# A decoder layer with two attentions and routed experts: work reordered in the first and last turns of both attentions

## What was changed

Four places of the programs are touched. In the self attention's first turns `normal_x` goes near the top of the turn after weighing, and `statistics` to its end. Near its end (`it.rep == B - 1`) the weighing of the last group and the four `spread` calls go ahead of the add of the projected output; in the other turns the order is unchanged or `weigh(it, 3)` goes ahead of the statistics. In the cross attention the product of output weight and gate leaves the "pro" turn and is spread over the "first" turn. In the "last" turn the scores of steps 2 and 3 are issued earlier, and the layouts and scatters of quarter 2 come after the last normalise, before those of quarter 3.

```diff
@@ self attention, VectorE
                 if cur:
                     weigh(it, 0)
+                if it.rep == 0:
+                    dve.wait_ge(rstd_done, 2)
+                    normal_x(it, 2)
...
+                if it.rep == B - 1:
+                    weigh(it, 3)
+                    for g in range(4):
+                        spread(it, 1, g)
                 if out:
                     bank = it.filled(dve, "wproj")
                     xp = x_sb[:, it.at(1, -2), 0:DX]
                     dve.wait_ge(xg_done, it.at(1, -1))
                     nc.vector.tensor_tensor(xp, xp, bank[:, 0:DX], ALU.add).then_inc(x_added, 1)
-                if rows and it.rep < B:
+                if rows and it.rep < B - 1:
                     for g in range(4):
                         spread(it, 1, g)
-                if 0 <= it.rep <= 1:
-                    dve.wait_ge(x_in[it.rep + 2], 16)
-                    statistics(*x_parts[it.rep + 2], 2, 12 + 6 * it.rep)
-                if cur:
+                if cur and it.rep != B - 1:
                     weigh(it, 3)
-                if it.m is None and it.rep <= 0:
-                    dve.wait_ge(rstd_done, it.rep + 2)
+                if it.rep == -1:
+                    dve.wait_ge(rstd_done, 1)
                     normal_x(it, 2)
...
+                if 0 <= it.rep <= 1:
+                    dve.wait_ge(x_in[it.rep + 2], 16)
+                    statistics(*x_parts[it.rep + 2], 2, 12 + 6 * it.rep)
@@ self attention, GpSimd
+                if cur:
+                    scale_rows(it, 3)
                 if 0 <= it.rep <= 1:
                     x_rstd(it.rep + 2)
-                if cur:
-                    scale_rows(it, 3)
@@ cross attention, ring order
-            "pro": [*next_turn, *columns.JOBS],
-            "first": [n for n in mid if n not in last_turn],
+            "pro": list(next_turn),
+            "first": ["q2", "q3", "wT0", "wT1", "trA0", "trB0", "k2", "k3", "wG0", "AV0", "wT2", "wT3", "xT", "v01", "v11", "cT",
+                      "wG1"] + mid[mid.index("trA1"):],
@@ cross attention, TensorE
-                if it.kind == "first":
-                    pe.wait_ge(sh.cw_done, 4)
                 if it.cur:
                     project_T(it, "q", 2)
                     project_T(it, "q", 3)
+                if it.kind == "first":
+                    pe.wait_ge(late_in, 16)
+                    turn_weight(it, 0)
+                    turn_weight(it, 1)
...
                     project_T(it, "k", 3)
+                    if it.kind == "first":
+                        columns.multiply(pe, start(pe, it, "wG0"), 0).then_inc(ring_filled, 1)
                     attend(it, 0)
+                    if it.kind == "first":
+                        turn_weight(it, 2)
+                        turn_weight(it, 3)
+                    if it.kind == "last":
+                        scores(it, 2)
                 if it.prev:
                     project_out(it, 1)
...
                     project_v(it, 0, 1)
+                    if it.kind == "last":
+                        scores(it, 3)
                     project_v(it, 1, 1)
                 if it.nxt:
                     turn_in(it, "c", c_sb, c_in)
+                if it.kind == "first":
+                    columns.multiply(pe, start(pe, it, "wG1"), 1).then_inc(ring_filled, 1)
...
-                if it.kind == "pro":
-                    for i in range(2):
-                        for n in (2 * i, 2 * i + 1):
-                            columns.turn(pe, start(pe, it, f"wT{n}"), n).then_inc(ring_filled, 1)
-                        columns.multiply(pe, start(pe, it, f"wG{i}"), i).then_inc(ring_filled, 1)
@@ cross attention, ScalarE ("last": expo 2 up, send 2 down; "first": the columns' copies)
+                    if it.kind == "last":
+                        expo(it, 2)
                     take_v(it, 0, 1)
                     take_v(it, 1, 1)
...
-                    send(it, 2)
+                    if it.kind != "last":
+                        send(it, 2)
...
+                if it.kind == "last":
+                    send(it, 2)
                 send(it, 3)
@@ cross attention, VectorE
+                if it.kind == "last":
+                    softmax_in(it, 2)
                 if it.prev:
                     add_out(it, 1)
                 if it.prev and it.kind != "tail":
                     router_stats(it)
+                if it.kind == "last":
+                    sums(it, 2)
...
+                if it.kind == "last":
+                    softmax_in(it, 3)
                 if it.prev and it.kind != "tail":
                     router_rows(it)
                 if it.cur:
                     take_out(it, 1)
@@ cross attention, GpSimd
-                    for n in to_send(it, t):
-                        dispatch.scatter(pool, n + 1, n % 3, xs_dram[0])
+                    for quarter in ((), (2, 3))[t == 3] if it.kind == "last" and t >= 2 else (t,):
+                        for n in to_send(it, quarter):
+                            dispatch.scatter(pool, n + 1, n % 3, xs_dram[0])
```

More of the change, by code:

```diff
@@ L1563, in project_out @@
                     pe.wait_ge(columns.done, 2)
+                    pe.wait_ge(sh.cw_done, 4)
                 last = three(bank[:, 0:DX], [((oT_hi[u][:, k, :], oT_lo[u][:, k, :]), weight(3, k, 0, DX)) for k in range(KO)])
@@ L1567, in project_out, with turn_weight @@
                 last.then_inc(ring_filled, 1)
+            def turn_weight(it, n):
+                columns.turn(pe, start(pe, it, f"wT{n}"), n).then_inc(ring_filled, 1)
             for it in turns(pe, PAIRS, 2, 0, LATE):
@@ L1596, in _ @@
                     turn_in(it, "c", c_sb, c_in)
+                if it.kind == "first":
+                    columns.multiply(pe, start(pe, it, "wG1"), 1).then_inc(ring_filled, 1)
                 if it.cur:
-                    scores(it, 2)
+                    if it.kind != "last":
+                        scores(it, 2)
                     turn_rows(it, 1)
@@ L1605, in _ @@
                     attend(it, 1)
-                    scores(it, 3)
+                    if it.kind != "last":
+                        scores(it, 3)
                 if it.cur:
@@ L1675, in _ @@
                     take_q(it, 3)
+                if it.kind == "first":
+                    for n in range(2):
+                        columns.take_turn(act, filled(act, it, f"wT{n}"), n)
                 if it.prev:
@@ L1686, in _ @@
                     expo(it, 1)
+                    if it.kind == "first":
+                        columns.take_hi(act, filled(act, it, "wG0"), 0)
                     take_out(it, 0)
+                    if it.kind == "first":
+                        for n in range(2, 4):
+                            columns.take_turn(act, filled(act, it, f"wT{n}"), n)
                     send(it, 1)
@@ L1698, in _ @@
                     sh.split_cross_hi(act, 3)
+                if it.kind == "first":
+                    columns.take_hi(act, filled(act, it, "wG1"), 1)
                 if it.cur:
                     take_turn(it, 1)
-                    expo(it, 2)
+                    if it.kind != "last":
+                        expo(it, 2)
                 if it.nxt:
@@ L1852, in _ @@
                     sums(it, 1)
+                    if it.kind == "first":
+                        columns.take_lo(dve, filled(dve, it, "wG0"), 0)
                     take_out(it, 0)
@@ L1866, in _ @@
                     take_in(it, "c", cT_hi_done, cT_done)
-                if it.cur:
+                if it.kind == "first":
+                    columns.take_lo(dve, filled(dve, it, "wG1"), 1)
+                if it.cur and it.kind != "last":
                     softmax_in(it, 2)
@@ L1884, in _ @@
                     sh.split_cross_lo(dve, 3)
-                    for i in range(2):
-                        columns.take_lo(dve, filled(dve, it, f"wG{i}"), i)
                 if it.cur:
```

## What the kernel has to compute

```python
def attn(x, w_attn, w_proj, ln_w):               # 16 query heads, 8 key/value heads, causal, gated
    qkvg = x @ w_attn
    q, k = rope(q), rope(k)
    logits = 2 * log(abs(q k^T / 8) + 1e-30) + log_G[:, :, :, None] - log_G[:, :, None, :]
    a = where(mask, exp(logits - max(logits)), 0)
    y = (a @ v) / (sum(a) + 1e-6)
    y = (y - mean(y)) / sqrt(var(y) + 1e-9) * ln_w   # over each head's 64 columns
    return y @ w_proj

def xattn(query, ctx, w_q, w_k, w_v, w_o):       # 16 heads of 64
    return softmax(q k^T / 8) v @ w_o

def ffn(x, gate_w, w1, w2):                      # 8 experts, the best 2 of each row
    top_logits, top_idx = top_k(x @ gate_w, 2)
    return sum over the 2 of softmax(top_logits) * (silu(x @ w1[e]) @ w2[e])

x = x + attn(layernorm(x), ...)
x = x + xattn(layernorm(x), ctx, ...)
x = x + ffn(layernorm(x), ...)
```

## The kernel as it stood

| what | value |
| --- | --- |
| median of 3 runs | 1599.21 us |
| profiled execution | 1601.11 us, its span 1599.4 us |
| TensorE busy | 1518.2 us, 95% |
| VectorE busy | 1141.2 us, 71% |
| ScalarE busy | 932.1 us, 58% |
| GpSimd busy | 825.8 us, 52% |
| mean granted clock of TensorE | 0.976 of full speed |

### Its profile

How to read it: one execution, slowest core, us unless ns; L and a number is a source line. 1 busy time by engine, 2 the same in 40 slices (tenths; PEclk the granted TensorE clock), 3 DMA queues, 4 the chain that set the end, 5 groups by cost and what they waited for, 6 DMA issues and landing times. The chain is left out here.

```text
span 1599.4 us, 39554 instructions
## 1 busy us (share of the span) xinstructions
PE 1518.2 (95%) x12472; PEld 1398.4 (87%) x12473; DVE 1141.2 (71%) x2730; ACT 932.1 (58%) x2277; POOL 825.8 (52%) x766
## 2 busy tenths in 40 slices
PE   6799999999999999799999999999899888999995
PEld 5799999999999999788999999898799767899994
DVE  7788888887888887567777777778877765333553
ACT  4577777777777777444444444444356666755552
POOL 4588888787888888312222222222236664732221
PEclk9899999999999999889999999999999989999998
DMA  5211111111111112120000000000001432422553
GB/s 159 94 64 47 46 46 51 56 54 46 46 46 46 46 47 77 34 87 8 8 7 7 7 7 7 7 13 8 8 28 48 129 113 68 140 80 64 164 176 130
DMA packets 67431, 92.73 MB, mean 58 GB/s; under 512 B 7579, under 2 KB 56095, under 8 KB 67361
## 3 DMA queue, kind: packets, MB, share of 16 engines
q1 hardware_dynamic: 57664, 72.55, 15.3%
q0 software_dynamic: 6816, 16.86, 2.9%
q10 hardware_dynamic: 2880, 2.43, 0.5%
HBM read 59.67 MB, written 33.97 MB: 59 GB/s over the span
## 5 line engine op out<-in xcount | busy, mean ns | idle before, releaser
L1897 POOL TENSOR_TENSOR p<-p,rden 128x512 f32<-128x512 f32 x128 | 130.5, 1041 | 345.6 <-DVE rden L1753 345.5
L1241 POOL TENSOR_TENSOR t<-t 128x384 f32<-128x384 f32 x128 | 152.0, 1197 | 42.9 <-DVE t L1029 42.5
L2319 POOL DMA_INDIRECT ys_dram<-y_out,idx_at x78 | 77.9, 999 | 152.7 <-ACT y_out L2171 137.2
L2243 DVE TENSOR_TENSOR hT_lo<-ring,hT_hi 128x512 fp32r<-128x512 f32 x78 | 53.9, 691 | 143.1 <-ACT hT_hi L2159 139.7
L1641 ACT COPY pT<-ring 128x512 f32<-128x512 f32 x128 | 68.9, 589 | 110.1 <-PE ring L1543 109.7
L743 PE MATMUL ring<-wa_lo,xT_hi 128*128 128x384 f32 (+2 forms) x320 | 126.2, 394 | 5.6 <-ACT qkT L910 3.0
L775 PEld LDWEIGHTS ring<-v,aT 128*128 128x128 f32 x1024 | 123.4, 192 | 2.8 <-issue 1.6
L775 PE MATMUL ring<-v,aT 128*128 128x65 f32 x1024 | 122.3, 273 | 1.7 <-ACT aT L889 1.1
L1247 POOL TENSOR_TENSOR f_sb<-var_y,pow_half 128x8 f32<-128x8 f32 x64 | 114.5, 1788 | 8.8 <-DVE var_y L1059 8.6
L1631 ACT ACTIVATE p<-p 128x512 f32<-128x512 f32 x128 | 81.1, 634 | 63.2 <-DVE p L1742 62.3
L744 PE MATMUL ring<-wa_hi,xT_lo 128*128 128x384 f32 (+2 forms) x320 | 114.8, 359 | 0.0
(11 more groups left out here) (261 smaller groups left out, 5315.9 us busy)
## 6 DMA issues: line engine op xcount, KB each, us to landing
gate_all<-gate_dram SPq DMA_DIRECT2D x32, 512.0 KB, 4.3
in<-xs_dram SPq DMA_DIRECT2D x78, 129.0 KB, 2.1
xs_dram<-zero_row SPq DMA_DIRECT2D x26, 258.0 KB, 4.5
pair<-ys_dram SPq DMA_DIRECT2D x20, 256.0 KB, 3.1
in<-in_ctx SPq DMA_DIRECT2D x16, 256.0 KB, 2.7
w_raw<-in_w SPq DMA_DIRECT2D x8, 512.0 KB, 6.2
xs_dram<-zero_row SPq DMA_DIRECT2D x26, 129.0 KB, 4.8
raw<-in_w SPq DMA_DIRECT2D x1, 3072.0 KB, 11.1
```

The lines of the kernel that those rows point to most:

```text
L1241: nc.gpsimd.tensor_tensor(t1[j][:], t1[j][:], t2[j][:], ALU.add).then_inc(rope_added, 1)
L1897: nc.gpsimd.tensor_tensor(p_sb[i][:], p_sb[i][:], rden[:, i, :].rearrange("p (h o) -> p h o", o=1).to_broadcast([P, 4, P]), ALU.mult).then ...
```

## On the chip

About level: a run takes 0.46% less time than it did.

The kernel takes 1590.82 us in the median of five runs (1586.57 to 1593.26), against 1598.4 us (1596.69 to 1599.4) before. The ratio is 0.9954 with a 95% interval of 0.9937 to 0.997, a saving of about 7.4 us. The profiled execution took 1590.82 us, its span 1589.1 us; TensorE's mean granted clock is 0.98 (0.976 before).

What follows compares the result with a forecast made beforehand. The prediction took TensorE, busy 95% of the span, plus its few waits to bound the kernel. Gains of 5 + 2 + 4 + 0.5 = 11.5 us led from 1599.2 to about 1588 us, range 1582 to 1594.

Steps and rivals of the forecast that it cites:

- The product: Block of output weight times gate, 682.2 to 691.3: its work fills gaps in the first pair's turn; gain 4 us.
- The rival that the product would stall the turn: First pair's turn: 6 us of product work stalls it through the shared ring; with two other losses 1604 us; slower 0.02.
- The end of the self attention: TensorE's 3.08 us wait for normalised outputs: four spreads moved ahead of an add start about 2 us earlier; gain 2 us.
- The opening: Self attention's second turn: normalising before the statistics removes TensorE's 5.77 us wait for normalised rows; gain 5 us.
- about 1 us comes back: Self attention's opening: the low part of xT queues behind the statistics, returning about 1 us of the removed wait.
- The last pair's turn: Scores moved up take 5 us off TensorE's path, but the experts' first rows come no sooner; gain about 0 to 1 us.
- GpSimd's last scatter: Last pair's turn: eight scatters behind the last normalise, ending near 1288 instead of 1286.1 us, set the experts' first rows.

## Afterwards

### Why the total fell into the forecast range, and why three of its four terms missed

The kernel went from 1598.4 to 1590.82 us (ratio 0.9954, 0.9937 to 0.997), where 1588 us were forecast, in a range of 1582 to 1594. That the total came this near is in part luck: three of the four terms missed, and their errors went opposite ways. **The main cause is one part: the product of the cross attention's output weight and the gate weight, moved out of a block of its own into the first pair's turn.** With that part alone the kernel took 1591.72 us beside 1596.45 us (ratio 0.9967, 0.9955 to 0.998); with everything else and the product back in its block it took 1596.25 us beside 1598.21 us (ratio 0.9996, 0.9975 to 1.0016, no gain that is clear of the noise). The forecast took the time to be TensorE's work plus its few waits, and priced a slow clock in the product's block alone. In the two traces TensorE's idle time stayed the same (81.2 us before, 80.7 us after), and its busy time fell by 9.8 us with the same number of matmuls, so what was gained in total is clock. The four terms, as they were forecast and as they came:

**The product: forecast 4 us, measured 5.7 us.** The mechanism was right and the term too small. Before, the block (four groups of transposes and two products) stood between the first projections and the first scores, from 682.21 to 691.27 us, 9.06 us, with waits of 0.87 and 0.82 us for ScalarE's copies and its second product at half clock:

```profile
668.93 1.06 PE L1493 MATMUL ring<-ident,in 128*128 128x128 f32 x8 [1.71 <-PEq L2341]
...
682.21 1.03 PE L297 MATMUL ring<-ident,raw 128*128 128x128 f32 x8
...
687.78 3.55 PE L308 MATMUL ring<-gate_sb,raw 128*128 128x8 f32 x16 [0.82 <-ACT raw L301]
691.27 2.08 PE L1533 MATMUL score<-kT,qT 64*128 64x128 f32 x16
...
722.77 1.16 PE L1533 MATMUL score<-kT,qT 64*128 64x128 f32 x16
```

The same places in the kernel after, where the scores follow the projections at once:

```profile
663.00 1.06 PE L1501 MATMUL ring<-ident,in 128*128 128x128 f32 x8 [1.70 <-PEq L2384]
...
673.77 1.16 PE L1541 MATMUL score<-kT,qT 64*128 64x128 f32 x16
...
708.61 1.16 PE L1541 MATMUL score<-kT,qT 64*128 64x128 f32 x16
```

The forecast took the block's slow clock into account, but not that of the turn behind it, whose granted clock was 0.50 from 690 to 696 us: the first 16 score matmuls took 2.08 us there and 1.16 us after. The account: 9.06 us of block gone, and 3.34 us more for the first pair's turn (34.84 in place of 31.50 us), 5.72 us in all. The turn took up work of about 5.8 us by its durations in the kernel after (four groups of transposes of a little over 1 us a pair, two products of 1.85 us) and grew by only 3.3 us; the rest is clock. Of the 5.7 us, 1.2 us are idle time (1.69 us in the block before, 0.48 us in the turn after) and 4.5 us are shorter busy time. The other traces agree: block and turn took 40.56 and 40.67 us in the two kernels with the block, and the turn with the product in it 34.8 to 34.9 us in all six without it. The rival that the product would stall the turn did not come true.

The stretch from the first projections on shrank by 8.2 us between the two profiled executions, but 2.5 us of this are the projections ahead of the block (10.77 in place of 13.28 us, at a granted clock of 0.59 from 672 to 678 us). They are not the product's: with the block put back they took 10.62 us at full clock, and in one kernel without a block they took 12.25 us, with a clock of 0.72 from 666 to 672 us. Why TensorE lost its clock within the block is argued and not separated: its two waits are short, and in the kernel after the granted clock was 1.00 from 642 to 708 us although TensorE waited 2.22, 1.21, 1.56 and 1.70 us for other work in that time. The Trainium skill, "TensorE: Matmul & The Clock Gate", section "What's actually happening", says that "the default state is throttled, and activity releases the throttle", with 1.2 and 2.4 GHz as its two levels. The trace before agrees: the product's 16 matmuls took 1.92 us at full clock and 3.55 us at half, and behind the block TensorE was busy without a gap from 690 to 696 us at a granted clock of 0.50 and had full clock again from 702 us on.

**The end of the self attention: forecast 2 us, measured 3.1 us in the two traces and 2.3 us in the mean of eight.** Right in mechanism and nearly in size, though the times do not settle it. VectorE's four sums of squares no longer stand behind an add that waits for TensorE, and the waits for normalised outputs there fall from 4.7 us (1.04, 3.08 and 0.63) to 3.4 us (2.22 and 1.21). The rest is clock, which does not follow from the change alone: from 648 to 660 us the granted clock was 1.00 in the kernel after, but in two of the other four traces with this part TensorE ran at 0.50 to 0.53 for 6 us there. With this part undone alone the kernel took 1593.75 us beside 1596.45 us (ratio 0.9976, 0.9962 to 0.999, against 0.9937 to 0.997 for the whole change), and the waits of 1.04 and 2.64 us were back.

**The opening: forecast 5 us, measured 0.5 us by the ninth turn in the two traces, and 1.6 us in the mean of eight.** The step that failed is "about 1 us comes back": that only this much returns when the low part of the transposed rows queues behind VectorE's statistics. The wait of 5.77 us did go, and TensorE was 5.8 us ahead at the next turn. Two short waits (0.56 and 1.29 us, the second for the low part of the transposed rows, behind the first statistics) and a stretch at a clock of 0.67 left 4.1 us of it at the turn after. There VectorE set the pace: its second statistics, 18 sequences, and what follows them, 8.6 us in all (69.96 to 78.56 us), have to be done ahead of the next low part in either order, and it came to that part at 78.56 us where it had come at 79.65 us before, 1.1 us earlier for a TensorE that was 4 us earlier. TensorE waited 4.48 us for it (1.07 us before), half clock followed (0.64 from 80 to 84 us), and the lead at the next turn was -0.5 us. The forecast named one return of about 1 us, and no second one behind a set of statistics more than twice as long as the first (8 sequences, which before began at 39.46 us and not at 39.80, where the row that the forecast read is cut off). How much comes back depends on the clock: in three of the five traces with the new order the granted clock was 0.84 to 0.86 from 50 to 60 us, VectorE's second statistics began earlier, and the ninth turn began 3.2 us ahead of the old order's mean; in the two with 0.67 it began 0.1 us ahead and 1.5 us behind. With the old opening restored alone the kernel took 1588.0 us beside 1598.21 us (ratio 0.9934, 0.9908 to 0.9959), so the times show neither a gain nor a loss by it, and rule out the 5 us.

**The last pair's turn: forecast 0 to 1 us gained, measured 2.8 us lost.** Here the mechanism itself was wrong. The forecast had the experts held back by GpSimd's last scatter, near 1288 us. It placed GpSimd's own work well: the last normalise ended 31.5 us after the turn's first scores, as forecast, and the last scatter was issued 42.2 us after them, where 42 us were forecast (1288 less 1245.95). But the experts did not hang on it: in the trace after that scatter is issued by 1274.2 us and the experts start at 1282.2 us, behind TensorE's own work. What cost the time was ScalarE, as its timeline in the kernel after shows:

```profile
1263.60 0.81 ACT L521 ACTIVATE raw<-x_sb,e_shift,e_rstd 128x512 f32<-128x512 f32 x1
...
1267.57 0.81 ACT L521 ACTIVATE raw<-x_sb,e_shift,e_rstd 128x512 f32<-128x512 f32 x1 [2.89 <-DMA xs_dram<-raw,b_send_at]
...
1268.56 1.99 ACT L267 CAST w_second<-raw 128x1024 fp32r<-128x1024 f32 x2
1270.45 1.06 ACT L1663 COPY pT<-ring 128x512 f32<-128x512 f32 x2
```

and GpSimd's:

```profile
1261.41 2.04 POOL L1939 TENSOR_TENSOR p<-p,rden 128x512 f32<-128x512 f32 x2 [4.92 <-DVE rden L1786]
1263.61 1.06 POOL L533 DMA_INDIRECT xs_dram<-raw,b_send_at  x1 [0.17 <-issue]
```

There are three send buffers and now four layouts in a row. The fourth has to wait for the first one's scatters, which GpSimd issues only after the last normalise; behind it ScalarE still casts two weights (1.99 us), and only then copies the transposed probabilities, which TensorE had ready at about 1264.4 us. TensorE stood idle for 7.28 us (1.27 us at that copy before) and then ran at half clock, as it had before: its 16 matmuls on the probabilities took 1.98 us, and 1.97 us before.

```profile
1283.49 1.97 PE L1554 MATMUL ring<-pT,c_v 128*64 128x128 f32 x16 [1.27 <-ACT pT L1641]
```

Those matmuls began 39.7 us after the turn's first scores in place of 37.5 us. The last normalise itself did start earlier, 29.4 us after the turn's first scores in place of 33.0, so about 3.6 us were won there and more than that lost behind it. With the layouts and scatters back in their places and the scores left up, the 7.28 us were 0.77 us and the stretch 47.14 us in place of 50.24; the normalise then waits again for four scatters of 1.27 us each, and no gain of the moved scores by themselves is shown. The kernel with this alone put back took 1587.58 us (ratio 0.9928, 0.9902 to 0.9955), which its interval does not set apart from the whole change; what shows the loss are the stretches, 49.5 to 50.2 us in the four traces with the late sends and 46.9 to 47.6 us in the four without. The Trainium skill, "TensorE: Matmul & The Clock Gate", section "Architectural detail: the array is 16× 32×32, not 1× 128×128", calls ScalarE and VectorE strict FIFO. The trace agrees, since a copy whose input was ready waited some 6 us for a layout and two casts ahead of it.

So the sum of 11.5 us was 4 us above the measured 7.4 us, and no further off because the errors went opposite ways: the product gave 1.7 us more than its term, the opening 3.4 to 4.5 us and the last turn 3 us less. Not separated is what remains of the two profiled executions' difference: 2.3 us in turns that the change does not touch, 2.5 us in the first projections, and -0.9 us in the experts.

### What to carry to other kernels

A wait that is taken away is worth only what the other engines can follow: VectorE still had all its statistics to do, and of TensorE's 5.8 us of lead up to 4.5 us became a wait for it two turns later. When work is moved in an in-order engine, ask what now stands behind it: four layouts in a row with three buffers made a copy wait for a DMA. A serial block between two stages can cost more than the waits in it, because the stage behind it starts at half clock too: this one held 1.7 us of waits, and its work moved into a turn with other work saved 5.7 us. Cut both traces at the same instructions and compare the stretches: differences of 2 to 3 us that the spread of the times hides can be read there, as long as several traces with and without a part agree. Two traces alone mislead: of the 8.2 us that these two showed around the block, 2.5 us were a stretch ahead of it that ran at another clock in this execution.

### What the runs showed of the hardware that was not expected

Where the half clock falls differs between executions of the same instructions, and waits hide or show it. Five traces have the same opening. In the kernel after, the granted clock is 0.67 from 50 to 60 us; TensorE then has full clock at 71 us, waits 4.48 us for VectorE, and reaches the next turn at 96.25 us. With the product back in its block the clock is 0.85 from 50 to 60 us, the scores at 70.7 us are at half clock (3.31 us in place of 2.06), the wait is 1.60 us, and the next turn begins at 92.34 us:

```profile
70.73 3.31 PE L757 MATMUL score<-qkT 64*128 64x128 f32 x32
...
76.67 0.45 PE L743 MATMUL ring<-wa_lo,xT_hi 128*128 128x400 f32 x1 [1.60 <-DVE xT_lo L1147]
...
92.34 0.38 PE L824 MATMUL ring<-ident,xn 128*128 128x128 f32 x2
```

So the same code lies 3.9 us apart at this turn: the low part came 2.4 us earlier (76.67 in place of 79.03 us), and no half clock followed, for another 1.5 us. The half clock at the scores cost nothing here, as TensorE still waited 1.60 us for VectorE behind them. All five traces fall on one side or the other: the two with a clock of 0.67 from 50 to 60 us begin that turn at 96.25 and 96.26 us, the three with 0.84 to 0.86 at 92.3 to 92.9 us. The spread of the times is of that size: 6.7 us over five runs of the kernel after, 9.4 us over twelve runs with the end of the self attention undone, each with no change of code between its runs.
